# Mixture-of-experts layer on one core: the up product comes out turned, from copied weights, and the first group's results are loaded and summed later

## What was changed

The up product exchanges its operands: each block of 128 columns of w1 and w2 is the stationary operand and the turned rows are the moving one, so the hidden tile comes out with the hidden features on the partitions. `turn_hidden` and `copy_hidden` go, and `down` follows `up` at a distance of two tiles instead of three. ScalarE copies the expert's 512 weight columns into one of two tiles ahead of each product; it reads the expert numbers itself. Silu is written into `hidden` and multiplied there in place. The loads of the first group's results stand twelve tiles later in SyncE's queue and one tile apart instead of two, the additions start 14 tiles later and take place in two of three tiles, and all stores of the first group stand behind the last row load, ahead of the loads of the last results.

```diff
@@ -50,10 +50,11 @@
 
 SENDS = (range(0, 0), range(0, 9)), (range(9, 10), range(10, 19)), (range(19, 20), range(20, 24))
 
-XRING, YRING, LOADED, UP, DOWN = 12, 28, 8, 1, 3
+XRING, YRING, LOADED, UP, DOWN = 12, 28, 8, 1, 2
 KH = HID // P
 Y_SEMS = 4
 SEND_FROM, SEND_EVERY = 38, 2
+RESULTS_AT = 24
 RESULTS = 4
 GATES_AT = 24
 
@@ -280,9 +281,8 @@
 
         cut = lambda at, size: room[:, at:at + size]
         xT = [cut(p * P, P) for p in range(2)]
-        silu = [cut(2 * P + p * HID, HID) for p in range(2)]
-        hidden = [cut(2 * P + (2 + p) * HID, HID) for p in range(2)]
-        hT = [cut(2 * P + (4 + p) * HID, HID) for p in range(2)]
+        hidden = [cut(2 * P + p * HID, HID) for p in range(2)]
+        w_up = [cut(2 * P + 2 * HID + p * 2 * HID, 2 * HID) for p in range(2)]
         y = cut(MASKS * SLOT + PACK, YRING * (D + 1)).rearrange("p (r c) -> p r c", r=YRING)
         results = cut(MASKS * SLOT + 3 * PACK, RESULTS * 2 * QPH * D).rearrange("p (r j t d) -> p r j t d", r=RESULTS, j=2, t=QPH)
         last_results = cut(SLOT, 2 * groups[1].graphs * 2 * QPH * D)\
@@ -335,7 +335,6 @@
         st_ps = ps("st_ps", [P, BANKS, HALF])
         pv_ps = ps("pv_ps", [P, HALF])
         h_ps = [s1_ps[:, 0, p * HALF:(p + 1) * HALF] for p in range(2)]
-        t_ps = [s1_ps[:, 1, p * HALF:p * HALF + HID] for p in range(2)]
         x_ps, y_ps = st_ps[:, 0, 0:P], [st_ps[:, 1 + p, 0:D] for p in range(2)]
 
         consts_done, pad_done, sel_step, sel_placed = sem("consts_done"), sem("pad_done"), sem("sel_step"), sem("sel_placed")
@@ -364,13 +363,14 @@
         xr_loaded = [sem(f"xr_loaded{r}") for r in range(XRING)]
         xr_turned, xrT_done = sem("xr_turned"), sem("xrT_done")
         h_done, silu_done, hidden_done = sem("h_done"), sem("silu_done"), sem("hidden_done")
-        turned, hT_done, y_done, y_scaled = sem("turned"), sem("hT_done"), sem("y_done"), sem("y_scaled")
+        w_placed, y_done, y_scaled = sem("w_placed"), sem("y_done"), sem("y_scaled")
         y_sent = [sem(f"y_sent{r}") for r in range(Y_SEMS)]
         results_loaded = [sem(f"results_loaded{r}") for r in range(RESULTS)]
         last_loaded = [sem(f"last_loaded{r}") for r in range(2 * groups[1].graphs)]
         summed, out_stored = two("summed"), sem("out_stored")
         slots = [g.slot_tiles for g in groups]
         EXPERT_TILES = sum(slots)
+        WEIGHTS = 16 * 3 * E // 4
         OWN = 2 * groups[0].graphs
         CONSTS, ROUTE_CONSTS = 6, 5
         SENT = groups[0].tiles // PER
@@ -415,6 +415,18 @@
                     eng.dma_start(pack[j * HD:(j + 1) * HD, 0, own, :],
                                   t.parts_dram[0, w, blocks[j]].rearrange("(h d) n -> d h n", d=HD)[:, own, :])\
                         .then_inc(arrived, 16)
+
+        def load_expert_numbers(eng, kind, expert, first):
+
+            k = first >= slots[0]
+            at = first - k * slots[0]
+            if at == 0:
+                eng.wait_ge(expert_known, k + 1)
+            _, numbers = nc.values_load_multi_w_load_instructions(
+                groups[k].expert[0:1, at:at + LOADED], engines=(kind,), min_val=0, max_val=E - 1,
+                skip_runtime_bounds_check_because="route() takes the least of its count and the last expert")
+            for i, value in enumerate(numbers):
+                expert[first + i] = value
 
         block = ctx.enter_context(nc.Block())
 
@@ -580,7 +592,6 @@
                         load_expert(*weights.pop(0))
             for piece in weights:
                 load_expert(*piece)
-            stored = 0
             for n in range(EXPERT_TILES):
                 load_rows(n)
                 if n == XRING - 1:
@@ -591,15 +602,13 @@
                 if n == XRING + 19:
                     store_xn2(HALVES - 1)
                     load_late(HALVES - 1)
-                at = n - (slots[0] + XRING + 12)
-                if at >= 0 and at % 2 == 0 and at // 2 < OWN:
-                    load_results(at // 2)
-                if at >= 9 and at % 2 == 1 and (at - 9) // 2 < OWN:
-                    store_out(stored)
-                    stored += 1
+                if 0 <= n - (slots[0] + XRING + RESULTS_AT) < OWN:
+                    load_results(n - (slots[0] + XRING + RESULTS_AT))
+            for c in range(OWN):
+                store_out(c)
             for c in range(OWN, HALVES):
                 load_last_results(c)
-            for c in range(stored, HALVES):
+            for c in range(OWN, HALVES):
                 store_out(c)
             sp.wait_ge(out_stored, 16 * HALVES)
 
@@ -960,18 +969,6 @@
 
             expert = {}
 
-            def load_expert_numbers(first):
-
-                k = first >= slots[0]
-                at = first - k * slots[0]
-                if at == 0:
-                    pe.wait_ge(expert_known, k + 1)
-                _, numbers = nc.values_load_multi_w_load_instructions(
-                    groups[k].expert[0:1, at:at + LOADED], engines=(mybir.EngineType.PE,), min_val=0, max_val=E - 1,
-                    skip_runtime_bounds_check_because="route() takes the least of its count and the last expert")
-                for i, value in enumerate(numbers):
-                    expert[first + i] = value
-
             def turn_rows(n):
                 r = n % XRING
                 pe.wait_ge(xr_loaded[r], 16 * (n // XRING + 1))
@@ -982,45 +979,38 @@
             def up(n):
                 p = n % 2
                 pe.wait_ge(xrT_done, n + 1)
+                pe.wait_ge(w_placed, n + 1)
                 if n > 1:
                     pe.wait_ge(hidden_done, n - 1)
-                nc.tensor.matmul(h_ps[p], xT[p], w12[:, expert[n], :], start=True, stop=True).then_inc(h_done, 1)
-
-            def turn_hidden(n):
+                for k in range(2 * KH):
+                    last = nc.tensor.matmul(h_ps[p][:, k * P:(k + 1) * P], w_up[p][:, k * P:(k + 1) * P], xT[p],
+                                            start=True, stop=True)
+                last.then_inc(h_done, 1)
+
+            def down(n):
                 p = n % 2
                 pe.wait_ge(hidden_done, n + 1)
                 if n > 1:
-                    pe.wait_ge(hT_done, n - 1)
-                for k in range(KH):
-                    last = nc.tensor.transpose(t_ps[p][:, k * P:(k + 1) * P], hidden[p][:, k * P:(k + 1) * P], t.ident[:, :])
-                last.then_inc(turned, 1)
-
-            def down(n):
-                p = n % 2
-                pe.wait_ge(hT_done, n + 1)
-                if n > 1:
                     pe.wait_ge(y_scaled, 2 * (n - 1))
                 for k in range(KH):
-                    last = nc.tensor.matmul(y_ps[p], hT[p][:, k * P:(k + 1) * P], w3_sb[:, expert[n], k, :],
+                    last = nc.tensor.matmul(y_ps[p], hidden[p][:, k * P:(k + 1) * P], w3_sb[:, expert[n], k, :],
                                             start=(k == 0), stop=(k == KH - 1))
                 last.then_inc(y_done, 1)
 
 
             pe.wait_ge(drained, order.loop)
             pe.wait_ge(s1_free, len(order.first))
-            pe.wait_ge(weights_loaded, 16 * 3 * E // 4)
-            load_expert_numbers(0)
+            pe.wait_ge(weights_loaded, WEIGHTS)
+            load_expert_numbers(pe, mybir.EngineType.PE, expert, 0)
             for i in range(EXPERT_TILES + DOWN):
                 if i % LOADED == LOADED // 2 and i + LOADED // 2 < EXPERT_TILES:
-                    load_expert_numbers(i + LOADED // 2)
+                    load_expert_numbers(pe, mybir.EngineType.PE, expert, i + LOADED // 2)
                 if 0 <= i - UP < EXPERT_TILES:
                     up(i - UP)
                 if i < EXPERT_TILES:
                     turn_rows(i)
                 if 0 <= i - DOWN < EXPERT_TILES:
                     down(i - DOWN)
-                if 0 <= i - 2 < EXPERT_TILES:
-                    turn_hidden(i - 2)
                 for stage, a in ring_beside(i):
                     beside(stage, a)
 
@@ -1129,28 +1119,35 @@
                     act.wait_ge(h_done, n - 1)
                 nc.scalar.activation(xT[p], x_ps, ACT.Copy).then_inc(xrT_done, 1)
 
+            expert = {}
+
+            def copy_weights(n):
+
+                p = n % 2
+                if n > 1:
+                    act.wait_ge(h_done, n - 1)
+                nc.scalar.activation(w_up[p], w12[:, expert[n], :], ACT.Copy).then_inc(w_placed, 1)
+
             def gate_up(n):
                 p = n % 2
                 act.wait_ge(h_done, n + 1)
                 if n > 1:
-                    act.wait_ge(hidden_done, n - 1)
-                nc.scalar.activation(silu[p], h_ps[p][:, 0:HID], ACT.Silu).then_inc(silu_done, 1)
-
-            def copy_hidden(n):
-                p = n % 2
-                act.wait_ge(turned, n + 1)
-                if n > 1:
                     act.wait_ge(y_done, n - 1)
-                nc.scalar.activation(hT[p], t_ps[p], ACT.Copy).then_inc(hT_done, 1)
```

(25 more changed lines are left out.)

## What the kernel has to compute

```python
x = x + attention(layernorm(x), adj)               # 8 heads of 16, masked by adj
n = layernorm(x)                                   # [8, 1024, 128]
probs = softmax(n @ gate_w + gate_b)               # 16 experts
top_probs, top_idx = top_k(probs, 2)               # then scaled to sum to 1
h1 = einsum("bsd,edh->bseh", n, w1)                # hidden 256
h2 = einsum("bsd,edh->bseh", n, w2)
hidden = silu(h1) * h2
expert_out = einsum("bseh,eho->bseo", hidden, w3)
x = x + einsum("bseo,bse->bso", expert_out, dispatch)
```

## The kernel as it stood

| | before |
|---|---|
| time, median of 3 runs | 1518.71 us (1516.72 to 1518.97) |
| profiled execution: its own time / its span | 1515.54 us / 1513.8 us |
| TensorE busy (matmul / weight load) | 1374.8 us (91%) / 756.9 us (50%) |
| VectorE / ScalarE / GpSimd busy | 935.0 / 843.4 / 791.0 us |
| granted TensorE clock, mean | 0.966 |

### Profiler output for the unedited kernel

The page is one execution under the profiler, slowest core; times in us unless marked ns, Lnnn a source line. Parts: engine busy times, 40 slices in busy tenths (PEclk is TensorE's granted clock), DMA queues, the critical chain, the costliest instruction groups (busy, mean ns, idle before and its releaser), DMA issues.

```text
span 1513.8 us, 30053 instructions
## 1 busy us (share of the span) xinstructions
PE 1374.8 (91%) x10472; PEld 756.9 (50%) x10472; DVE 935.0 (62%) x2252; ACT 843.4 (56%) x1712; POOL 791.0 (52%) x710
## 2 busy tenths in 40 slices
PE   2479999999999999999999999999995999999664
PEld 1134555555555555455555545544552666666442
DVE  4577766767676777767677776787610454444343
ACT  1425666666666666666666656655673555555322
POOL 7523653355356236534623753527777467777333
PEclk8779999999999999999999999999998999999997
DMA  6988217114511712361171227103462333332454
GB/s 161 205 308 161 57 62 119 41 55 84 102 31 66 122 36 67 69 110 36 56 113 57 66 58 123 36 15 98 136 191 90 106 99 90 91 86 72 138 164 119
DMA packets 136227, 147.49 MB, mean 97 GB/s; under 512 B 13511, under 2 KB 104274, under 8 KB 136080
## 3 DMA queue, kind: packets, MB, share of 16 engines
q1 hardware_dynamic: 125904, 127.06, 35.5%
q0 software_dynamic: 9216, 16.94, 3.3%
q10 hardware_dynamic: 960, 1.57, 0.7%
HBM read 96.98 MB, written 50.63 MB: 98 GB/s over the span
## 4 chain that ended last, share of the span: by engine, by line
PE 77%; DVE 6%; POOL 6%; DMA 5%; issue 4%; SPq 1%; ACT 1%; ACTq 0%; DVEq 0%; POOLq 0%
PE pv_ps L811 15%; PE st_ps L793 14%; PE st_ps L797 13%; PE s_ps L826 13%; PE s_ps L987 8%; PE st_ps L1004 4%; DMA room<-ytok_dram 3%; DVE dump L1171 2%; PE s_ps L995 2%; PE st_ps L891 1%; POOL xs_dram L679 1%; POOL xn L659 1%; DMA room<-parts_dram 1%; PE st_ps L980 1%; PE st_ps L861 1%
## 5 line engine op out<-in xcount | busy, mean ns | idle before, releaser
L1171 DVE CUSTOM_DVE_ANT_0 dump<-s_ps,room 128x1024 bf16<-128x1024 f32 x512 | 621.5, 1223 | 297.1 <-PE s_ps L826 237.7
L1041 ACT ACTIVATE hold<-st_ps 128x512 f32<-128x512 f32 x1024 | 579.5, 597 | 326.7 <-PE st_ps L797 326.7
L637 POOL TENSOR_SCALAR room<-adj_in 128x1024 bf16<-128x1024 int32 x64 | 232.3, 3630 | 369.0 <-issue 193.1
L797 PEld LDWEIGHTS st_ps<-identb,room 128*128 128x128 bf16 x4096 | 317.6, 98 | 175.7 <-issue 11.3
L793 PE MATMUL st_ps<-room 120*128 120x512 bf16 x1024 | 394.1, 385 | 8.2 <-ACT area L1096 5.6
L797 PE MATMUL st_ps<-identb,room 128*128 128x128 bf16 x4096 | 398.2, 219 | 0.0
L826 PE MATMUL s_ps<-room 96*128 96x512 bf16 x1024 | 311.7, 386 | 45.5 <-DMA room<-parts_dram 31.3
L811 PE MATMUL pv_ps<-hold 128*32 128x512 f32 x2048 | 275.9, 606 | 0.0
L793 PEld LDWEIGHTS st_ps<-room 120*128 120x128 bf16 x1024 | 100.2, 98 | 271.0 <-ACT hold L1041 196.4
L743 POOL DMA_INDIRECT ytok_dram<-room x160 | 155.9, 975 | 116.7 <-DVE room L1421 71.2
L987 PE MATMUL s_ps<-room 128*128 x320 | 177.6, 637 | 2.4 <-ACT room L1130 1.0
(11 more groups left out here) (142 smaller groups left out, 1184.3 us busy)
## 6 DMA issues: line engine op xcount, KB each, us to landing
adj_in<-in_adj_dram SPq DMA_DIRECT2D x64, 512.0 KB, 3.7
room<-parts_dram SPq DMA_DIRECT2D x84, 256.0 KB, 14.4
parts_dram<-area SPq DMA_DIRECT2D x32, 384.0 KB, 2.6
hold<-xs_dram SPq DMA_DIRECT2D x160, 65.0 KB, 1.9
room<-ytok_dram SPq DMA_DIRECT2D x32, 256.0 KB, 3.1
xs_dram<-wide SPq DMA_DIRECT2D x1, 7280.0 KB, 22.4
adj_in<-xn_dram SPq DMA_DIRECT2D x48, 128.0 KB
room<-in_L_ffn_w_dram SPq DMA_DIRECT2D x12, 512.0 KB, 4.9
```

The source lines that it names most:

```text
L637: nc.gpsimd.tensor_scalar(mask[:, mask_slot(n), q, :], adj_in[:, tile % ADJ_RING, :], 0.0, MASKED, ALU.is_le, ALU.mult).then_inc(mask_done, 1)
L797: last = nc.tensor.matmul(out[:, qt * P:(qt + 1) * P], mask[:, mask_slot(n), qt, kt * P:(kt + 1) * P], t.identb[:, :], start=False, stop=( ...
L1041: nc.scalar.activation(probs[:, u % P_RING, :], src, ACT.Exp, scale=SCALE).then_inc(drained, 1)
L1171: nc.vector.tensor_tensor_reduce(out=dump[:, k % 2, :], in0=s1_ps[:, k % S1_SLOTS, :], in1=mask[:, mask_slot(n), qt, :], scale=1.0, scalar ...
```

## On the chip

The edit saved 3.2% of the run time.

The kernel after takes 1469.7 us (median of 4 runs, 1467.99 to 1470.08), the kernel before 1518.84 us on the same chip: a ratio of 0.9677, with a 95% interval of 0.966 to 0.9694, so 49 us less (46 to 52). The two differences are not the same because the profiled execution of the kernel before, with 1515.54 us, was 3.3 us faster than its median.

A forecast was written before the change was run, and what follows sets the result against it. GpSimd's sends were taken to cap the gain at 47 us. Stalls (36 us), shorter tile (8) and shorter pipeline (1.6) make 46; less 1.5 for the tail and 2 for VectorE is 42: 1477 us, range 1467 to 1488.

The forecast's parts named there:

- Stalls of the first group's results: Expert phase after 1405 us: two tiles take 6.38 us instead of 3.4, twelve times; some 36 us lost should go.
- one tile of pipeline: Expert phase: the pipeline gets one tile shorter, which gives 1.6 us.
- The shorter tile: Steady stretch of the expert phase: 1.64 us a tile instead of 1.69, about 8 us less over the phase.
- The cap by GpSimd: Sends without pause from 1252.87 us: 196 us for the late ones, last ends near 1449 us, gain at most 47 us.
- VectorE in the late additions: Late additions of results: VectorE needs about 1.8 us a tile, which costs another 2 us.
- The tail: Behind the last send: 17 us stays and grows by 1 or 2 us, first group's stores being ahead of last loads.

## Afterwards

### Why the prediction was right, and what it had wrong

The forecast was 1477 us, 42 less, as a sum of five terms. It came to 49 us less in the median times and 46.1 in the spans of the two profiled executions, which the stages below add up to. The main cause is that VectorE no longer stands still for loads of results that were queued one tile ahead of their addition. With the additions alone moved four tiles later, and nothing else changed, the kernel took 1482.75 us against 1516.91 before, and VectorE waited for no load until the last tile was done.

**Stalls of the first group's results: right, 36 us forecast.** The prediction took the cycle from the chain of waits: addition, scaling, release of a row load in SyncE's queue, load of results, next addition, 6.38 us for two tiles. The chain of waits of the kernel before shows it between two additions (start us, us, what; L1421 ends the scaling of a tile, L496 is the load of rows, L515 that of results):

```profile
1405.05 0.70 DVE x L1431
...
1407.06 0.07 DVE room L1421
...
1407.19 0.33 SPq L496
...
1407.57 0.43 SPq L515
...
1408.05 3.36 DMA room<-ytok_dram
...
1411.43 0.70 DVE x L1431
```

Tiles 129 to 159 took 86.1 us before. At the rhythm of the tiles ahead of them (1.725 us) they would have taken 51.8, so the stalls cost 34.4 us; in the kernel after the stretch takes 50.5. With the loads as late as in the kernel after, but each addition one tile behind its load, the stretch took 69.6 us: being late does not help without a lead. The clock had little part in it: in the stretch of the kernel before, where TensorE was busy for 44.9 of 73 us, the granted clock fell three times from 2.4 to 1.2 GHz, for 3.4 us each, and the three pairs of tiles concerned took 7.7, 6.4 and 6.3 us, so it cost at most some 1.4 us, in the first of them; in the kernel after it stayed at 2.4 GHz until 1450 us. The Trainium skill says in "DMA: Bandwidth & Descriptors", Rules for kernel authors, to issue a DMA early and to wait on its semaphore late; the runs agree, and early was here counted from what stands ahead of the load in the queue that issues it.

**What the prediction did not see: the two parts of the change overlap.** It put the stalls down to the later loads and additions alone, and gave the turned product 8 us and one tile of pipeline (1.6 us). The product alone, with the results where they were, took 1480.5 us, 36 less, and the placement alone 1480.2 us, 37 less; both together 49. The link is the distance between up and down, three tiles before and two after. The scaling moves one step forward, and it releases the queue for the load of results one tile sooner. With the scaling alone put back by one step the kernel took 1520.0 us and the cycle was 6.2 us for two tiles again. The forecast for the whole change holds, since the lead of four tiles covers it either way, but whoever used its terms for the first part alone would have been some 27 us off.

**The shorter tile: right in its mechanism, the term that was sized worst.** It was forecast that the 0.21 us of the two turns would mostly be lost again, as up then waits for the turned rows: 0.74 us from the turn of the rows to the first matmul of up, 0.9 us for the eight matmuls, 1.64 us a tile instead of 1.69. The trace has 1.63: the weight load of up begins 0.63 us after the turn, and a weight load takes 0.11 us to its matmul, for which TensorE here had nothing left to do. With up two tiles behind the turn the tile took 1.45 us, with all the same work: the round trip, not the matmuls, the weight loads or ScalarE, set the 1.63. "TensorE: Matmul & The Clock Gate" of the Trainium skill, Step-by-step: what each phase is for, says that weight loads can be pulled ahead of running matmuls; in the steady runs of eight the trace agrees (eight loads of 0.19 us within 0.97 us, beside the matmuls), but the first of them waited for the same semaphore as its matmul and was not hidden. The term was 8 us and came to about 12: 9.6 us up to tile 129, and 2.5 us in the thirty tiles behind it. The forecast compared a plain tile with a plain tile, 1.69 and 1.64 us. But tiles 120 to 128 took 13.80 us before, 0.28 more than eight of 1.69, and 13.14 after, 0.10 more than eight of 1.63: once in eight tiles, where expert numbers are loaded into registers, the kernel before lost more than the kernel after. The prediction took TensorE to be busy without a gap here; it sat idle for 0.19 us at 1310 us and for 0.16 us at 1338 us. On average a tile went from 1.725 to 1.643 us.

**The cap by GpSimd: the figure was near, but it was not what ended the kernel after.** The prediction added up GpSimd's sends (196 us from the first late one on), let the last end near 1449 us, and so allowed a gain of at most 47 us. The last send of the kernel after began at 1450.16 us. But GpSimd had caught up with the tiles by then: at tile 129 it sent a tile 7.8 us after its scaling, from tile 153 on 0.8 to 1.1 us after it, and the 0.8 us stand behind the last tiles of the kernel before as well. The send at 1448.89 us had 0.64 us of idle time ahead of it instead of the 0.30 of a full row. So the tile loop ended the phase, and GpSimd added at most 0.3 us. Where it did set the end, with up two tiles behind the turn and the last row turn 14.7 us earlier, the last send came 2.2 us later still, and ended at 1453.3 us, 4 us behind the sum, as ten of the late sends took 1.07 to 1.40 us instead of 0.97 and GpSimd paused now and then, twice for 1.6 to 2.0 us. There 15 us of TensorE's time bought nothing in the end.

**VectorE in the late additions: 2 us forecast.** Thirty tiles at the rhythm of the kernel after (1.64 us) are 49.3 us, and the stretch took 50.5, so it was at most about 1.2 us. The prediction counted 1.8 us of VectorE's time a tile there. The rows of the kernel after have 0.74 us for a tile's three operations, which overlap a little, and 1.40 us for an addition every one and a half tiles, so 1.67 us, about as long as the tile.

**The tail: wrong sign.** It was expected to grow by 1 or 2 us, as the first group's stores now stand ahead of the last loads. From the last send to the end it shrank from 18.5 to 17.5 us. In the kernel before, four of the first group's stores waited in the queue behind the last loads, and eight stores ran at the end; in the kernel after, four do. All three other kernels with the old order of stores show 18.5 to 19.1 us here, and all three others with the new one 16.7 to 17.3, so the order of the stores goes with some 1 to 2 us. No kernel changed it alone.

The 42 us of the forecast and the 46.1 of the spans differ by the shorter tile (+4.1), the tail (+2.5) and VectorE's additions (+0.8), less the stalls (34.4 instead of 36), the pipeline's one tile (0.9 instead of 1.6 us) and a phase that began 1.0 us later.

### What to carry to other kernels

Count the lead of a load in steps of the consumer's loop, from the instruction that releases the issuing queue to the instruction that waits, and not from its place in the program: with a lead of one step two tiles took 6.4 us, with two steps 4.4 (8.8 for four tiles), and with five 3.4, with no wait left. A change of a pipeline's depth moves that release too, so look through all queues that wait on it before you book the gain on one of two edits. Before making a loop shorter, add up the engine behind it that already runs without a pause: it can decide how much of the gain reaches the end. Look also at whether it still has a backlog when the loop ends, as this tells which of the two sets the time.

### What the runs showed of the hardware

The fp32 up product as two instructions of 512 moving columns and as eight instructions of 128 moving columns took nearly the same time, 0.92 and 0.89 us (1301.48 to 1302.40 before; 1302.49, which is 0.11 behind the first weight load, to 1303.38 after): the eight weight loads (0.19 us each) cost nothing but the 0.11 us ahead of the first. ScalarE's copy of 128x512 fp32 from SBUF to SBUF took 0.632 us. In the stretches with additions some of GpSimd's sends took 1.1 to 1.5 us instead of 0.97. In the eight traces, from 1390 us to the first group's last addition, 50 sends took longer than 1.05 us, and every one of them ran at the same time as one of VectorE's additions of 128x512 fp32 in SBUF. None of the 186 sends that met no addition was longer, though 54 of them ran at a DMA share above 0.8, so a busy DMA alone did not lengthen a send. Of the 107 sends that met an addition, 57 took at most 1.05 us.
